# Routing pieces written at earlier places: tables of the second half one to two attention tiles up, the choice at the front of the first expert stage

## The chip, the cores and the metric

One NeuronCore of a Trainium2 chip runs the whole program as one launch. The metric is the device time of that launch in microseconds (us). The engines are TensorE (PE, matmuls; PEld are its weight loads), VectorE (DVE), ScalarE (ACT) and GpSimd (POOL); SyncE (SP) issues plain DMAs, POOL issues the indirect ones. Each engine works through its own list of instructions in order and waits on semaphores.

## The reference, cut to what matters

The input has 32 tiles of 128 tokens, each token 128 wide, and 77 context rows for each tile. Two layers follow each other, each with cross-attention and a mixture of experts. The part around the change is the first layer:

```python
x = x + tanh(g_xattn[0]) * L0_xattn(layernorm(x), ctx, ctx, ...)   # 16 heads, then an MLP of 512
x = x + tanh(g_ffn[0])   * L0_ffn(layernorm(x), ...)
# L0_ffn: 64 experts in 8 groups; 8 experts of the 4 best groups for each token
scores = sigmoid(x @ gate_w.T)
choice = scores + gate_bias            # group score: sum of the 2 best of a group; 4 groups stay
_, topk_idx = top_k(masked, 8)
rw = 2.5 * scores[topk_idx] / sum      # written into a (tokens, 64) table
out = sum_e rw[:, e] * (silu(x @ Wg[e].T) * (x @ Wu[e].T)) @ Wd[e].T + shared(x)
```

The second layer has a one-head attention with a sigmoid and 16 experts, all computed for all tokens.

## The kernel before, in words

The tokens are cut into two **chunks** of 16 tiles, and each chunk's routing into two **halves** of 8 tiles. The program order on every engine is written by hand: attention of chunk 0, its MLP (`ffn`), attention of chunk 1, its MLP, expert stage 0 (chunk 0), expert stage 1 (chunk 1), then the second layer as one stream.

**Attention** runs over the 16 tiles `b` of a chunk. For each tile PE does the transposes of the next inputs (L1790, L1791), queries and keys (L1796, L1801), `p` (L1817), `g` (L1824), `o` (L1834); ACT squares and copies; DVE normalises (L1302 to L1307) after the next tile's inputs (L1277, L1278). In chunk 1's attention DVE does one piece of chunk 0's routing behind each tile: `routing(n)` is called with n = the tile's number in the chunk.

**Routing of a half** is a chain: `choose` in nine parts (L1493 to L1537: the best groups, the eight best experts, `SELB` as a 0/1 table, `CSB` as its sums), then `ranks` and `total` on PE (L1773 to L1783, running counts, copied out by ACT L1083 and L1087), then on DVE `counts_a` or `counts_b`, `positions_of` and `rows_of_positions` (the last write of `POS` is L1632). `table_of_both` (L1610 to L1617) gives the list of experts for the slots. Only when `POS` of a half stands can POOL **scatter** its 8 tiles: 8 indirect DMAs for each tile (L966) write the tokens, sorted by expert, to memory. Half 0 is released by `t_rw`, half 1 again by `t_rw`.

**An expert stage** has 48 steps of four 128-row slots. In step `k` PE does a piece of the shared expert if `SHARED_AT` names the step (L2001, L2003, L2007; 32 pieces in stage 0), the transposes of `hT(k-1)` (L1970) and of the next slots `T(k+2)` (L1953), `gu(k+1)` (L1961) and `down(k-2)` (L1980). DVE does `h(k+1)` (L1658 to L1663), `y_out(k-2)` (L1671) and, in stage 0, a piece of chunk 1's routing by a table of step numbers (`COUNTS_A`, `CHOOSE_AT`, `TOTAL_AT`, ...). SP loads slots (L863) and stores results (L867), each in its place in SP's list. At the front of a stage SP's list is:

```python
for i in range(2):
    sp.wait_ge(p_sc[i], 16 * TOPK * (TC // 2) * (c + 1))   # all scatters of the chunk have landed
...
if c == 0:
    sp.wait_ge(m_o, B // G)                                # PE's last matmul of the MLP
```

so that no slot of stage `c` is loaded before its chunk's whole scatter has landed; for stage 1 these waits stand behind the seven last stores of stage 0. POOL's list is scatter of chunk 0, scatter of chunk 1, gather of chunk 0 (L985, which waits for all stores of stage 0), gather of chunk 1. Scatter 0 and the gathers are also held back to the pace of the stage that they run beside.

Of the kernel before, what the change touches and what calls it, by code (L numbers as in the profile page):

```python
# [47 lines left out]
TC = B // CHUNKS  # L48
G = 4
# [49 lines left out]
def build(nc, a):  # L99
    one = lambda i: bass.ds(i, 1)  # L100
    ctx = ExitStack()
    with ctx:
# [145 lines left out]
        NRK = 4  # L248
# [748 lines left out]
        def _(act):  # L997
# [4 lines left out]
            def attention(c, begin=False):  # L1002
# [55 lines left out]
                for b in range(lo, hi - 1):  # L1058
                    out2(a_qt, a_qte, QT[b % 2], b)
                    q_sq(b + 1)  # L1060
                    out2(a_p, a_pe, PB, b)
                    roots(b + 1, 0)
                    k_sq(b + 1)
                    if c:
                        if b == lo:
                            total_out(c - 1, 0, 7)
                        if b == lo + T_RANKS:
                            ranks_out(c - 1, 1)
                        if b == lo + T_TOTAL:
                            total_out(c - 1, 1, 7)  # L1070
                    g_out(b, 0)
                    g_out(b, 1)
                    if b + 2 < hi:
                        qk_in(b + 2)
                    roots(b + 1, 1)
# [118 lines left out]
        def _(dve):  # L1194
# [75 lines left out]
            def attention(c, begin=False):  # L1270
# [67 lines left out]
                def routing(n):  # L1338
                    if n == 0:
                        counts_a(c - 1)  # L1340
                    elif n == 1:
                        positions_of(0)
                    elif n == 2:
                        rows_of_positions(c - 1, 0, 2 * G)
                        choose(c - 1, 1, (0,))
                    elif n == 3:
                        choose(c - 1, 1, (1, 2))
                    elif n == 4:
                        choose(c - 1, 1, (3, 4))
                    elif n == 5:  # L1350
                        choose(c - 1, 1, (5,))
                    elif n == 6:
                        choose(c - 1, 1, (6,))
                    elif n == 7:
                        choose(c - 1, 1, (7, 8))
                    elif n == 8:
                        chosen_scores(c - 1, 0)
                    elif n == 9:
                        counts_b(c - 1, 0)
                        counts_b(c - 1, 1)  # L1360
                    elif n == 10:
                        positions_of(1, 0)
                        positions_of(1, 1)
                    elif n == 11:
                        positions_of(1, 2)
                        rows_of_positions(c - 1, 2 * G, TC)
                    elif n == 12:
                        table_of_both(c - 1, 0)
                        table_of_both(c - 1, 1)
                    elif n == 13:  # L1370
                        chosen_scores(c - 1, 1)

                def body(b, first=False, last=False):
# [275 lines left out]
            def experts(c):  # L1649
# [23 lines left out]

                last = CHUNKS - 1
                if not c:
                    choose(last, 0, (5,))

                def routing(k):
                    if k == -1:
                        choose(last, 0, (6,))  # L1680
                    elif k == 0:
                        choose(last, 0, (7, 8))
                    elif k == 1:
                        dve.wait_ge(m_z, B // G)
                        tile_stats(slice(2 * G, TC), part=0)
                    elif k == 2:
                        tile_stats(slice(2 * G, TC), part=1)
                    elif k == COUNTS_A:
                        counts_a(last)
                    elif k == COUNTS_A + 1:  # L1690
                        positions_of(0)
                    elif k == COUNTS_A + 2:
                        rows_of_positions(last, 0, 2 * G)
                    elif k == COUNTS_A + 3:
                        dve.wait_ge(p_sc[1], 16 * TOPK * (TC // 2) * last)
                        routed_z(last, 2)
                    elif k == COUNTS_A + 4:
                        routed_z(last, 3)
                    elif 0 <= k - CHOOSE_AT < 9:
                        choose(last, 1, (k - CHOOSE_AT,))  # L1700
                    elif k in (TOTAL_AT + 1, TOTAL_AT + 2):
                        counts_b(last, k - TOTAL_AT - 1)
                    elif k in (TOTAL_AT + 3, TOTAL_AT + 4, TOTAL_AT + 5):
                        positions_of(1, k - TOTAL_AT - 3)
                    elif k == TOTAL_AT + 6:
                        rows_of_positions(last, 2 * G, TC)
                    elif k in (TOTAL_AT + 7, TOTAL_AT + 8):
                        table_of_both(last, k - TOTAL_AT - 7)
                    elif k in (TOTAL_AT + 9, TOTAL_AT + 10):
                        chosen_scores(last, k - TOTAL_AT - 9)  # L1710
                if c:
                    dve.wait_ge(r_x, B // G)
                    start = (c - 1) * TC
# [47 lines left out]
        def _(pe):  # L1761
# [23 lines left out]
            def attention(c, begin=False):  # L1785
# [73 lines left out]
                for b in range(lo, hi - 1):  # L1859
# [17 lines left out]
                    if c and b in (lo + 1, lo + T_RANKS, lo + T_TOTAL):  # L1877
                        pe.wait_ge(t_rout, {lo + 1: 2, lo + T_RANKS: 3, lo + T_TOTAL: 4}[b])
                    if b > lo:
                        o(b - 1)  # L1880
                qT(hi - 1)
# [62 lines left out]
            def experts(c):  # L1944
# [39 lines left out]
                def shared(g, j):  # L1984
                    if j == 0:
                        pe.wait_ge(r_x, g)
                        if g == 0:
                            pe.wait_ge(t_rout, NRK + 2)
                        if g == 1:
                            pe.wait_ge(t_s, 2 * CHUNKS)  # L1990
                        if g == 3:
# [20 lines left out]
                for k in range(-2, SS + 2):  # L2012
# [22 lines left out]
                        total(7, GC // 2)  # L2035
                    elif k in ROWS_AT:
                        if k == ROWS_AT[0]:
                            pe.wait_ge(r_x, 1)
                        else:
                            pe.wait_ge(r_te, B // G - 1)  # L2040
                        rows(B // G - 2 + ROWS_AT.index(k), 7)
                    elif k == LOGITS_AT:
                        logits(2 * CHUNKS - 1, 7)
                    elif k == RANKS_AT:
                        pe.wait_ge(r_x, 3)
# [85 lines left out]
```

## Time and profile before

| | us |
|---|---|
| three runs | 1163.65, 1167.57, 1169.84 (median 1167.57) |
| the profiled execution | 1165.01, its span 1163.2 |
| PE busy in the span | 1058.2 (91%) |
| DVE busy | 842.2 (72%) |
| ACT, POOL busy | 622.2, 515.6 |

The span runs from the first to the last instruction of the profile; 1.8 us of the execution lie around it. Times within the span are counted from its start. An engine's idle time is given in brackets behind the row that ended it, with what released it. A released load or store counts from its issue, and a row of the chain of waits tells which work ended last at that moment.

### The profile page before, as it was taken

How to read it: one execution, taken by the hardware profiler on the slowest of the kernel's cores; microseconds unless marked ns; L12 is line 12 of the kernel's file. 1: busy time of each engine (PE TensorE's matmuls, PEld its weight loads, DVE VectorE, ACT ScalarE, POOL GpSimd, SP SyncE). 2: the span in 40 equal slices, each digit the busy share in tenths (PEclk: the TensorE clock that was granted, in tenths of full speed). 3: DMA queues.
4: the chain of work that ended last, by engine and by line, in shares of the span. 5: the costliest groups of instructions: out<-in, count | busy, mean ns of one | idle time of the engine just before them, and what ended most of it. 6: DMA issues, size and time to landing. Idle time of an engine off the chain costs nothing.

```text
span 1163.2 us, 21134 instructions
## 1 busy us (share of the span) xinstructions
PE 1058.2 (91%) x6888; PEld 806.2 (69%) x6888; DVE 842.2 (72%) x2832; ACT 622.2 (53%) x1080; POOL 515.6 (44%) x520
## 2 busy tenths in 40 slices
PE   4999998959999988699999968998989999998998
PEld 2566665635566656588888858997976666766776
DVE  4987776777998966575665434878785988989743
ACT  2656664436566545245443424554536666765775
POOL 0000000000677477247727777777745777771000
PEclk9999999969999999799998988999989999999999
DMA  9999200000111034245544746775655554564332
GB/s 272 315 287 321 110 1 1 1 0 1 44 51 50 30 88 115 88 156 177 188 134 136 223 163 203 219 223 182 195 190 174 169 206 149 166 209 169 116 132 80
DMA packets 105620, 166.77 MB, mean 143 GB/s; under 512 B 13604, under 2 KB 64836, under 8 KB 100870
## 3 DMA queue, kind: packets, MB, share of 16 engines
q1 hardware_dynamic: 89003, 131.84, 34.8%
q0 software_dynamic: 16512, 33.59, 9.8%
q8 instruction: 59, 0.97, 0.4%
q14 instruction: 46, 0.38, 0.1%
HBM read 95.91 MB, written 69.47 MB: 142 GB/s over the span
## 4 chain that ended last, share of the span: by engine, by line
PE 57%; DVE 22%; issue 7%; POOL 6%; DMA 3%; ACT 3%; SPq 0%; POOLq 0%; DVEq 0%; ACTq 0%
PE PS L1961 8%; PE PS L1980 6%; PE PS L735 6%; PE PS L723 5%; POOL sorted_rows L966 5%; PE PS L1953 3%; PE PS L1824 3%; PE PS L1801 3%; PE PS L1970 3%; PE PS L1834 3%; PE PS L1796 3%; PE PS L1817 3%; PE PS L2007 2%; DVE sb_A L560 2%; DVE sb_N L1302 2%
## 5 line engine op out<-in xcount | busy, mean ns | idle before, releaser
L966 POOL DMA_INDIRECT sorted_rows<-sb_XR,sb_POS x256 | 253.8, 991 | 438.8 <-DVE sb_POS L1632 359.6
L985 POOL DMA_INDIRECT sb_Y<-sorted_out,sb_POS x256 | 259.4, 1013 | 98.8 <-issue 66.1
L735 PEld LDWEIGHTS PS<-sb_RT,sb_A 128*128 128x128 f32 x1024 | 131.4, 191 | 76.5 <-issue 41.7
L735 PE MATMUL PS<-sb_RT,sb_A 128*128 128x128 f32 x1024 | 137.1, 277 | 8.2 <-DVE sb_A L560 7.9
L1961 PE MATMUL PS<-sb_WGU,sb_A 128*128 x768 | 136.2, 321 | 0.0
L1671 DVE TENSOR_TENSOR sb_A<-PS,sb_A 128x512 f32<-128x512 f32 x96 | 66.3, 691 | 90.2 <-PE PS L1980 88.6
L1961 PEld LDWEIGHTS PS<-sb_WGU,sb_A 128*128 128x128 f32 x768 | 120.4, 197 | 0.0
L1980 PE MATMUL PS<-sb_RW,sb_A 88*128 x768 | 106.0, 282 | 14.1 <-DVE sb_A L1671 13.8
L560 DVE SCALAR_TENSOR_TENSOR sb_A<-sb_A,sb_RW 128x512 f32<-128x512 f32 x124 | 85.0, 690 | 44.6 <-ACT sb_A L411 41.9
L411 ACT ACTIVATE sb_A<-sb_A 128x512 f32<-128x512 f32 x128 | 91.6, 717 | 45.7 <-DVE sb_A L560 45.6
L723 PE MATMUL PS<-sb_WGU,sb_RT 128*128 128x512 f32 x224 | 115.1, 596 | 0.0
L1134 ACT ACTIVATE sb_A<-PS 128x512 f32<-128x512 f32 x96 | 57.3, 597 | 104.3 <-PE PS L1953 103.1
L1980 PEld LDWEIGHTS PS<-sb_RW,sb_A 88*128 88x128 f32 x768 | 99.6, 197 | 17.8 <-issue 17.8
L405 ACT ACTIVATE sb_A<-PS,sb_A 128x512 f32<-128x512 f32 x128 | 87.2, 681 | 36.7 <-PE PS L723 36.4
L1302 DVE TENSOR_REDUCE sb_N<-sb_A 128x16 f32<-128x1024 f32 x64 | 77.5, 1211 | 11.3 <-ACT sb_A L1018 11.3
L1953 PE MATMUL PS<-sb_CON,sb_A 128*128 128x128 f32 x384 | 61.2, 285 | 22.1 <-issue 11.8
L1307 DVE TENSOR_TENSOR sb_A<-PS,sb_RN 128x1024 f32<-128x1024 f32 x64 | 78.2, 1222 | 2.2
L1031 ACT ACTIVATE sb_A<-PS 128x1024 f32<-128x1024 f32 x48 | 49.2, 1024 | 48.9 <-PE PS L1817 28.4
L1824 PEld LDWEIGHTS PS<-sb_AW,sb_A 128*64 128x64 f32 x1024 | 55.2, 137 | 26.5 <-ACT sb_A L1031 16.7
L1824 PE MATMUL PS<-sb_AW,sb_A 128*64 128x128 f32 x1024 | 63.0, 276 | 2.2 <-ACT sb_A L1031 2.2
L1953 PEld LDWEIGHTS PS<-sb_CON,sb_A 128*128 128x128 f32 x384 | 47.6, 148 | 23.3 <-issue 23.1
L1146 ACT ACTIVATE sb_A<-PS 88x512 f32<-88x512 f32 x96 | 56.1, 584 | 6.5 <-PE PS L1970 6.5
(320 smaller groups left out, 1919.2 us busy)
## 6 DMA issues: line engine op xcount, KB each, us to landing
sb_RW<-routing SPq DMA_DIRECT2D x31, 1024.0 KB, 7.9
sorted_rows<-sb_RT SPq DMA_DIRECT2D x2, 12288.0 KB, 78.4
sb_A<-sorted_rows SPq DMA_DIRECT2D x96, 256.0 KB
sorted_out<-sb_A SPq DMA_DIRECT2D x96, 256.0 KB
sb_WGU<-in_wgu SPq DMA_DIRECT2D x1, 5664.0 KB, 61.1
sorted_rows<-sb_XR,sb_POS POOLq DMA_INDIRECT x256
sb_Y<-sorted_out,sb_POS POOLq DMA_INDIRECT x256
sb_RW<-in_wd SPq DMA_DIRECT2D x1, 2816.0 KB
```

Of the source, the lines that this page charges most:

```text
L405: nc.scalar.activation(HM[j % 4], bank(j % 4), ACT.Relu, scale=-1.0, bias=CAP[:, j % E1:j % E1 + 1]).then_inc(l_hm, 1)
L411: nc.scalar.activation(SG[j % 2], HM[j % 4], ACT.Silu, scale=-ALPHA, bias=CAP[:, E1:E1 + 1]).then_inc(l_sg, 1)
L560: v.scalar_tensor_tensor(SX[k % 4], SG[k % 2], (LIMIT + 1.0) / ALPHA, weights, ALU.mult, ALU.mult).then_inc(l_sx, 1)
L723: mm(bank(j % 4), W1E[:, j % E1, :], tt(j // E1), start=True, stop=True).then_inc(l_h, 1)
L735: ins = mm(PS[:, 4 + g % 2, t * D:(t + 1) * D], SX[k % 4][:, t * P:(t + 1) * P], W2E[:, e, :], start=False, stop=(e == E1 - 1 and t == G - 1))
L966: pool.indirect_dma_start(out=xs[c], in_=XR[:, t, :], in_offset=None, out_offset=bass.IndirectOffsetOnAxis(ap=POS[:, b * TOPK + k:b * TOPK ...
L985: pool.indirect_dma_start(out=GBUF[r][:, k * D:(k + 1) * D], out_offset=None, in_=ys[c], in_offset=bass.IndirectOffsetOnAxis(ap=POS[:, b * ...
L1302: v.tensor_reduce(N2[0:n, h], squares.rearrange("p (h d) -> p h d", h=H), AX_X, ALU.add).then_inc(a_n2, 1)
L1824: ins = mm(PS[r:r + DH, 5 + h // 8, (h // 2 % 4) * D:(h // 2 % 4 + 1) * D], PB[:, h * DH:(h + 1) * DH], WH[:, h, :], start=True, stop=True)
L1953: ins = nc.tensor.transpose(PS[:, 0, t * P:(t + 1) * P], XB[i % 4][:, t, :], ID)
L1961: ins = mm(gu_bank[i % 2][:, t, 0:1 + 2 * EI], EXT[i % 2][:, t * P:(t + 1) * P], WGU[:, e[t], :], start=True, stop=True)
L1980: ins = mm(PS[:, 6, t * D:(t + 1) * D], EHT[i % 2][:, t * P:(t + 1) * P], WD[:, e[t], :], start=True, stop=True)
```

## The change

The pieces keep their code; they are called at other places.

- In chunk 1's attention, `routing(n)` does `counts_a` and `positions_of(0)` both at n = 0, so that half 0's rows come at n = 1 and no longer 2; the parts of `choose` for half 1 are packed so that they end at n = 6 and no longer 7; `ranks` of half 1 is at tile 7 and no longer 8 and `total` in the same tile, behind `g`, and no longer in tile 9; the tables of half 1 follow at n = 7 to 9 and no longer 9 to 11.
- In expert stage 0, the parts 5 to 8 of `choose` for half 0 of chunk 1 all stand ahead of the first step; `ranks`, `total`, `counts_a` and what follows come one to two steps sooner; `choose` for half 1 starts at step 11 and no longer 12, its tables are ready at step 25 and no longer 29. The shared expert's pieces move from steps 4 to 7, 12 to 19 and 24 to 43 to steps 11 to 18 and 22 to 45.

```diff
-        RANKS_A, TOTAL_A, COUNTS_A = 1, 2, 3
-        ROWS_AT, LOGITS_AT, CHOOSE_AT = (8, 9), 10, 12
-        RANKS_AT, TOTAL_AT = 22, 23
-        SHARED_AT = [*range(4, 8), *range(12, 20), *range(24, 44)]
-        T_RANKS, T_TOTAL = 8, 9
+        RANKS_A, TOTAL_A, COUNTS_A = 0, 1, 1
+        ROWS_AT, LOGITS_AT, CHOOSE_AT = (7, 8), 9, 11
+        RANKS_AT, TOTAL_AT = 20, 21
+        SHARED_AT = [*range(11, 19), *range(22, 46)]
+        T_RANKS = 7
...
                     if n == 0:
                         counts_a(c - 1)
+                        positions_of(0)
                     elif n == 1:
-                        positions_of(0)
-                    elif n == 2:
                         rows_of_positions(c - 1, 0, 2 * G)
                         choose(c - 1, 1, (0,))
...
-                    if c and b == lo + T_TOTAL:
-                        pe.wait_ge(a_y, b)
+                    g(b)
+                    if c and b == lo + T_RANKS:
                         pe.wait_ge(t_rout, 3)
                         total(7, GC)
-                    g(b)
...
                 if not c:
-                    choose(last, 0, (5,))
+                    choose(last, 0, range(5, 9))
...
-                    elif k == TOTAL_AT + 6:
+                    elif k == TOTAL_AT + 4:
                         rows_of_positions(last, 2 * G, TC)
```

DVE, behind the first tile of chunk 1's attention: the last rows of `counts_a`, then, before, the next tile's inputs (L1277).

```order
L1566 TENSOR_TENSOR sb_NT<-sb_RT,sb_NT 128x64
L1567 TENSOR_SCALAR sb_RT<-sb_NT 128x64
L1277 TENSOR_SCALAR sb_ZT<-sb_X,sb_STX 128x128
L1278 TENSOR_SCALAR sb_RW<-sb_RW,sb_STX 77x128
L1290 SCALAR_TENSOR_TENSOR sb_Y<-sb_X,sb_STX,sb_ROWS 128x128
```

The same place after the change (lines from here on stand two lower in the changed file):

```order
L1564 TENSOR_TENSOR sb_NT<-sb_RT,sb_NT 128x64
L1565 TENSOR_SCALAR sb_RT<-sb_NT 128x64
L1592 TENSOR_TENSOR sb_RT<-sb_RT 128x512
L1596 TENSOR_TENSOR sb_RT<-sb_RT,sb_SELB 128x512
L1598 MAX sb_RT<-sb_RT 128x8 x8
L1277 TENSOR_SCALAR sb_ZT<-sb_X,sb_STX 128x128
L1278 TENSOR_SCALAR sb_RW<-sb_RW,sb_STX 77x128
```

The three rows of `positions_of(0)` now stand between `counts_a` and the inputs that PE transposes next.

DVE at the front of expert stage 0, before: part 5 of `choose` (L1520, L1522), then `h(0)`, part 6 (L1526), `h(1)`, and part 7 from L1529.

```order
L1520 TENSOR_TENSOR sb_RT<-sb_RT 128x512
L1522 MAX sb_RT<-sb_RT 128x8 x8
L1658 TENSOR_TENSOR sb_A<-sb_A,PS 128x352
L1659 TENSOR_SCALAR sb_A<-PS 128x4
L1660 RECIPROCAL sb_A<-sb_A 128x4
L1663 SCALAR_TENSOR_TENSOR sb_A<-sb_A 128x4
L1526 MATCH_REPLACE sb_RT<-sb_RT 128x64 x8
L1658 TENSOR_TENSOR sb_EX<-sb_EX,PS 128x352
L1659 TENSOR_SCALAR sb_A<-PS 128x4
L1660 RECIPROCAL sb_A<-sb_A 128x4
L1663 SCALAR_TENSOR_TENSOR sb_A<-sb_EX,sb_A 128x4
L1529 TENSOR_SCALAR sb_SELB<-sb_RT 128x512
```

After, at the same place:

```order
L1518 TENSOR_TENSOR sb_RT<-sb_RT 128x512
L1520 MAX sb_RT<-sb_RT 128x8 x8
L1524 MATCH_REPLACE sb_RT<-sb_RT 128x64 x8
L1527 TENSOR_SCALAR sb_SELB<-sb_RT 128x512
L1528 TENSOR_TENSOR sb_RT<-sb_SELB 128x256
L1530 TENSOR_TENSOR sb_RT<-sb_RT 128x128
L1532 CAST sb_CSB<-sb_RT 128x64
L1535 TENSOR_TENSOR sb_CSB<-sb_CSB,sb_RT 128x64
L1656 TENSOR_TENSOR sb_A<-sb_A,PS 128x352
```

All of `choose` now stands ahead of `h(0)` (L1656 in the changed file).

PE in chunk 1's attention, before: the end of `ranks` (L1777), `g`, `o`, a tile's start, and `total` (L1783) ahead of the next tile's `g`.

```order
L1777 MATMUL PS<-sb_SELB,sb_ONB 128x64
L1824 MATMUL PS<-sb_AW,sb_A 64x128 x16
L1834 MATMUL PS<-sb_RW 128x128 x8
L1809 MATMUL PS<-sb_CON,sb_A 128x128 x8
L1796 MATMUL PS<-sb_AW,sb_RW 128x512 x2
L1817 MATMUL PS<-sb_A,sb_RW 128x512 x2
L1790 MATMUL PS<-sb_CON,sb_ZT 128x128
L1791 MATMUL PS<-sb_CON,sb_RW 128x77
L1801 MATMUL PS<-sb_AW,sb_RW 77x512 x2
L1783 MATMUL PS<-sb_CSB,sb_ONB 128x64
L1824 MATMUL PS<-sb_AW,sb_A 64x128 x16
```

After, one tile sooner:

```order
L1775 MATMUL PS<-sb_SELB,sb_ONB 128x64
L1822 MATMUL PS<-sb_AW,sb_A 64x128 x16
L1781 MATMUL PS<-sb_CSB,sb_ONB 128x64
L1832 MATMUL PS<-sb_A 128x128 x8
L1807 MATMUL PS<-sb_CON,sb_A 128x128 x8
```

`total` moved to between `g` and `o` of the tile that does `ranks`; ACT copies it out behind that tile's two copies of `g`, and `o` (L1832) waits for that copy. SP's list of DMAs and POOL's are the same row by row.

## Rows read from the trace of the kernel before

**Rows 1.** Page of the profile, first line.

```profile
span 1163.2 us, 21134 instructions
```

**Rows 2.** Chain of waits, end of stage 0 and start of stage 1: start, us, what.

```profile
689.80 11.78 issue
701.58 1.10 PE PS L1953 x4
```

**Rows 3.** Chain of waits, start of expert stage 0.

```profile
472.74 2.46 DMA sorted_rows<-sb_XR,sb_POS
...
475.27 2.63 DMA sb_A<-sorted_rows
...
478.03 1.10 PE PS L1953 x4
```

**Rows 4.** POOL in order of time: start, us, line, [idle before, releaser].

```profile
293.46 1.42 POOL L966 DMA_INDIRECT sorted_rows<-sb_XR,sb_POS  x1 [293.01 <-DVE sb_POS L1632]
...
390.33 0.96 POOL L966 DMA_INDIRECT sorted_rows<-sb_XR,sb_POS  x1 [11.54 <-DVE sb_POS L1632]
...
507.84 1.28 POOL L966 DMA_INDIRECT sorted_rows<-sb_XR,sb_POS  x1 [33.90 <-DVE sb_POS L1632]
...
610.50 1.28 POOL L966 DMA_INDIRECT sorted_rows<-sb_XR,sb_POS  x1 [21.15 <-DVE sb_POS L1632]
...
694.53 0.96 POOL L966 DMA_INDIRECT sorted_rows<-sb_XR,sb_POS  x1 [0.31 <-issue]
```

**Rows 5.** SP's queue in order of time, end of stage 0.

```profile
675.70 15.18 SPq L867 DMA_DIRECT2D sorted_out<-sb_A  x7
696.83 0.33 SPq L872 DMA_DIRECT2D sb_AW<-in_ctxT  x1
...
697.63 12.35 SPq L863 DMA_DIRECT2D sb_A<-sorted_rows  x8
```

**Rows 6.** PE in order of time: a tile's transposes, and the MLP's end.

```profile
274.12 0.33 PE L1790 MATMUL PS<-sb_CON,sb_ZT 128*128 128x128 f32 x1
...
465.49 3.81 PE L1920 MATMUL PS<-sb_W,sb_A 128*128 128x128 f32 x32 [1.85 <-ACT sb_A L1108]
```

**Rows 7.** DVE in order of time, chunk 1's attention: routing pieces and next inputs.

```profile
271.98 0.18 DVE L1562 TENSOR_SCALAR sb_RT<-sb_NT 128x64 uint32<-128x64 f32 x1
...
273.47 0.35 DVE L1277 TENSOR_SCALAR sb_ZT<-sb_X,sb_STX 128x128 f32<-128x128 f32 x1
...
281.20 0.68 DVE L1594 TENSOR_TENSOR sb_RT<-sb_RT 128x512 f32<-128x512 f32 x1
...
283.78 0.35 DVE L1277 TENSOR_SCALAR sb_ZT<-sb_X,sb_STX 128x128 f32<-128x128 f32 x1
...
343.75 0.41 DVE L1529 TENSOR_SCALAR sb_SELB<-sb_RT 128x512 bf16<-128x512 f32 x1
...
364.69 0.18 DVE L1573 TENSOR_SCALAR sb_RT<-sb_NT 128x64 f32<-128x64 f32 x1
```

**Rows 8.** PE's waits by releaser in 478 to 692: total us, times, longest.

```profile
PE PS L2003 <- DVE sb_ZT L1718: 1.7, 3, 1.1
PE PS L1773 <- DVE sb_CSB L1537: 1.2, 1, 1.2
```

**Rows 9.** POOL's gathers in stage 1, and DVE's use of tile 7.

```profile
695.80 1.00 POOL L985 DMA_INDIRECT sb_Y<-sorted_out,sb_POS  x1 [0.30 <-issue]
...
775.82 0.94 POOL L985 DMA_INDIRECT sb_Y<-sorted_out,sb_POS  x1 [0.30 <-PE PS L1953]
...
782.10 0.68 DVE L1639 TENSOR_TENSOR sb_Y<-sb_Y 128x512 f32<-128x512 f32 x1
```

**Rows 10.** Busy time of windows: us, PE, PEld, DVE, ACT, POOL, PEclk, DMA, GB/s.

```profile
480.00:488.00 8.00, 8.00 (x40) 7.75 (x40) 3.76 (x25) 4.47 (x7) 0.00 (x0) 0.67 0.34 103
632.00:640.00 8.00, 8.00 (x32) 6.92 (x33) 1.23 (x2) 1.54 (x3) 6.08 (x7) 0.57 0.30 93
704.00:712.00 8.00, 7.95 (x49) 7.62 (x48) 2.52 (x11) 3.71 (x8) 5.97 (x7) 0.80 0.65 179
```

More of the change, by code:

```diff
@@ L1675, in experts @@
                 if not c:
-                    choose(last, 0, (5,))
+                    choose(last, 0, range(5, 9))
                 def routing(k):
[L1679 to L1683, printed above, removed]
+                    if k == 0:
                         dve.wait_ge(m_z, B // G)
                         tile_stats(slice(2 * G, TC), part=0)
-                    elif k == 2:
-                        tile_stats(slice(2 * G, TC), part=1)
                     elif k == COUNTS_A:
@@ L1694, in routing @@
                     elif k == COUNTS_A + 3:
+                        tile_stats(slice(2 * G, TC), part=1)
+                    elif k == COUNTS_A + 4:
                         dve.wait_ge(p_sc[1], 16 * TOPK * (TC // 2) * last)
                         routed_z(last, 2)
-                    elif k == COUNTS_A + 4:
+                    elif k == COUNTS_A + 5:
                         routed_z(last, 3)
@@ L1700, in routing @@
                         choose(last, 1, (k - CHOOSE_AT,))
[L1701 to L1704, printed above, removed]
-                    elif k == TOTAL_AT + 6:
+                    elif k == TOTAL_AT + 1:
+                        counts_b(last, 0)
+                        counts_b(last, 1)
+                    elif k == TOTAL_AT + 2:
+                        positions_of(1, 0)
+                        positions_of(1, 1)
+                    elif k == TOTAL_AT + 3:
+                        positions_of(1, 2)
+                    elif k == TOTAL_AT + 4:
                         rows_of_positions(last, 2 * G, TC)
+                    elif k in (TOTAL_AT + 5, TOTAL_AT + 6):
+                        table_of_both(last, k - TOTAL_AT - 5)
                     elif k in (TOTAL_AT + 7, TOTAL_AT + 8):
-                        table_of_both(last, k - TOTAL_AT - 7)
-                    elif k in (TOTAL_AT + 9, TOTAL_AT + 10):
-                        chosen_scores(last, k - TOTAL_AT - 9)
+                        chosen_scores(last, k - TOTAL_AT - 7)
                 if c:
@@ L1871, in attention @@
                         ranks(c - 1, 1)
-                    if c and b == lo + T_TOTAL:
-                        pe.wait_ge(a_y, b)
+                    g(b)
+                    if c and b == lo + T_RANKS:
                         pe.wait_ge(t_rout, 3)
                         total(7, GC)
-                    g(b)
-                    if c and b in (lo + 1, lo + T_RANKS, lo + T_TOTAL):
-                        pe.wait_ge(t_rout, {lo + 1: 2, lo + T_RANKS: 3, lo + T_TOTAL: 4}[b])
+                        pe.wait_ge(t_rout, 4)
+                    if c and b == lo + 1:
+                        pe.wait_ge(t_rout, 2)
                     if b > lo:
@@ L1987, in shared @@
                         if g == 0:
-                            pe.wait_ge(t_rout, NRK + 2)
-                        if g == 1:
                             pe.wait_ge(t_s, 2 * CHUNKS)
-                        if g == 3:
+                        if g == 2:
                             pe.wait_ge(t_rout, NRK + 4)
@@ L2037, in experts @@
                         if k == ROWS_AT[0]:
-                            pe.wait_ge(r_x, 1)
+                            pe.wait_ge(t_rout, NRK + 2)
                         else:
@@ L2044, in experts @@
                     elif k == RANKS_AT:
-                        pe.wait_ge(r_x, 3)
+                        pe.wait_ge(r_x, 2)
                         ranks(CHUNKS - 1, 1)
```

26 lines of the change are left out of this document (12 added, 14 removed).

## The prediction, made before the changed kernel ran

> **What bounds the kernel now.** I read the page first, then the chain of waits, then each engine's list at the two places where the chain leaves PE. The page says that PE is busy for 91% of the span, so what can be won are the places where it stands. The chain has two large ones that belong to the routing. At the end of expert stage 0 PE stands for 11.78 us [rows 2]; at its start the chain goes through a scatter and a load: the last scatter of chunk 0 has landed at 475.20 (472.74 + 2.46), the first load is issued at 475.27, and PE begins at 478.03 [rows 3], though the MLP before it ended at 465.49 + 3.81 = 469.30 [rows 6]. So PE is idle for 8.7 us there.
>
> POOL's list shows why both scatters end late. The first half of scatter 0 starts at 293.46, the second at 390.33 after 11.54 us without its table; scatter 1 starts at 507.84, its second half at 610.50 after 21.15 us of waiting, and its last issue is at 694.53 [rows 4]. SP then issues the first load of stage 1 at 697.63 [rows 5]. Once a half has its table it runs back to back: 390.33 to 475.20 is 84.9 us, 293.46 to 390.33 without the wait is 85.3 us. A table that is ready sooner moves the scatter's end by as much. What the change is worth is how much of that reaches PE.
>
> **Part 1, attention: what is late next.** Half 0's rows come one tile sooner, half 1's tables two. The three pieces from `counts_b` to `POS` take 390.33 - 364.69 = 25.6 us and begin behind the ninth tile now; they will begin where part 7 of `choose` stands today, at 343.75 [rows 7], plus what the attention loses before. With 2.5 us for that (below) and 1 us for the new order on PE, half 1 is ready at 343.75 + 3.5 + 25.6 = 373 and the scatter ends at about 373 + 84.9 = 458, 17 us sooner. But SP also waits for the MLP's last matmul, today at 469.30. So the load is released by the MLP, not by POOL, and of 17 us only 475.27 - 469.4 = 5.9 can arrive.
>
> The attention itself pays for the packing. In chunk 1 DVE sets the pace of the tiles with a large piece. Behind the first tile it does `counts_a` from 271.98 to 273.47, and PE takes the inputs that follow at 274.12 without having waited for them [rows 6, 7]: there is no slack. `positions_of(0)`, 281.20 to 283.78 [rows 7], is now put in front of these inputs: 2.58 us, and PE stands for about 2.5. Behind later tiles the same pieces stand one or two places earlier, and their sum is unchanged, so I take nothing there. At tile 7 `o` waits for ACT's copy of `total`, which stands behind two copies of `g`; I put that wait at about 1 us, mostly made good in the two later tiles that lose their piece. Behind the wait stand `o`, the next `qT`, and with them DVE's next tile. I take 2.5 us for the attention, bounds 0 (DVE catches up, as nothing is added) and 4.5 (tile 0, tile 7, and 1 us of uneven tiles). The MLP then ends at 471.8 and PE begins stage 0 at 471.8 + 0.1 + (478.03 - 475.27) = 474.7: a gain of 3.4 us, bounds 1.4 and 5.9.
>
> **Part 2, inside stage 0.** PE waits 1.2 us for `CSB` at step 1 and 1.7 us in three places for DVE's shared piece [rows 8]. Parts 6 to 8 now run while PE loads, so the first wait goes; the longest of the others (1.1 us) has no shared piece left in steps 4 to 7. Against it, steps 22 to 25 hold routing pieces of DVE that had two more steps to spread over, beside shared ones. The number of instructions is the same on every engine, and the shared pieces cost what they cost wherever they stand. I take 1.2 + 1.1 - 0.8 = 1.5 us gained; bounds are 3 gained and 1 lost.
>
> **Part 3, between the stages.** Half 1's table of chunk 1 comes 4 steps sooner. 48 steps between 478.03 and 689.80 make 4.4 us a step, so the scatter ends some 17 us sooner, far ahead of the stage's end. What is late next is SP's own list: the waits for the scatter stand behind the seven last stores, whose last is issued by 675.70 + 15.18 = 690.88 [rows 5]. From the released wait to the first load SP needs 697.63 - 696.83 = 0.80 for two context loads. So the load goes out at 691.7 and not 697.63: 5.9 us gained, and PE's 11.8 us of standing become 5.9. The load took 701.58 - 697.63 = 3.95 us here and 2.76 at the start of stage 0; I keep 3.95 (bounds 5.0 and 7.1 gained).
>
> **The gather** of chunk 0 stands behind scatter 1 on POOL and starts at 695.80 [rows 9]. It also needs the stage's last store; 690.88 plus 2.63 (a load of the same size [rows 3]) is 693.5. It wins 2.3 us where PE wins 5.9, so it starts 3.6 us later within stage 1. Tile 7's last gather is off POOL at 776.76 and DVE takes it at 782.10 [rows 9]: 5.3 us of room become 1.7. A scatter lands 2.46 us after its start [rows 3], and its row on POOL is 0.96 to 1.28 us long [rows 4], so it lands 1.2 to 1.5 us after the row's end; that leaves some 0.4 us of room, and 0.5 us of loss for tiles nearby; bounds 0 and 3. The Trainium skill (Perfetto Trace Analysis, section "DMA Instruction — SWDGE (GPSIMD)") says that such a row ends when the descriptors are made and not when the data have moved. By the rows taken alone the loss would be 0, by that rule about 0.5; the landing above agrees with it.
>
> **Sum.** -3.4 - 1.5 - 5.9 + 0.5 = -10.3 us; the bounds taken together -16 and -2.4. The profiled execution took 1165.01, of which 1.8 lie around its span [rows 1], so it would take 1154.7. The median of the runs stands 2.6 above it; counted from there it is 1157.3. I take 1156.
>
> **TensorE's clock.** After both waits the granted clock was at its lower level, 1.2 GHz: a share of 0.67 in 480 to 488 and 0.80 in 704 to 712 are 5.3 and 3.2 us of half speed once PE had begun again, and it also fell within stage 0 without a long wait, 0.57 in 632 to 640, 6.9 us [rows 10]. The sum leaves these stretches as they are.
>
> **Rivals.**
> *The clock stays up (0.13).* With waits of 2.9 and 5.9 us and not 8.7 and 11.8, PE could keep 2.4 GHz. The half-speed work, 478.03 to 485.3 and 701.58 to 707.2, would then take half the time: 3.6 and 2.8 us more gained, 1149 to 1150. Against it: it fell in 632 to 640 while PE was busy all 8 us. The Trainium skill (TensorE: Matmul & The Clock Gate, section "Part 1: The HAM clock gate (the "warmup" mystery)") says that half rate is the state of rest and that activity releases it; by it shorter waits should leave more at full rate, but the row just named does not bear it out alone.
> *Packing eats the gain (0.20).* If DVE's uneven tiles cost 5.9 us, the MLP's end eats all of part 1, and the gather lags its full 3: -1.5 - 5.9 + 3 = -4.4 us, 1162 to 1163. For it: DVE has no slack in the packed tiles; against it: the total of pieces is unchanged, and tiles 12 and 13 become empty.
> *Slower (0.05).* PE's new waits (2.5 us behind tile 0, smaller ones in the packed tiles and steps 22 to 25) each let the clock fall as at 632. One such stretch costs 6.9 / 2 = 3.4 us; the gain of 10.3 is used up by three, and from the fifth on the kernel is slower by more than 0.5%: 1172 or above. For it: the fall at 632; against it: PE's waits for DVE in stage 0 are 2.9 us in all now [rows 8], and the change takes the longest of them away.
>
> **How the numbers follow.** The sum has 0.62. A measurement of this kernel tells about 0.5% (5.8 us) from no change. The sum's own range, 1151 to 1161, lies mostly beyond that; with the clock's case faster has 0.71, the packing case and the sum's short end give 0.24 for the same, 0.05 stays for slower. The range for 8 in 10 takes in the clock's case and most of the packing one: 1148 to 1163.
>
> **What would show it.** In the new trace: POOL has no wait, or one of under 3 us, between the halves of scatter 0, which ends near 458; the chain at the start of stage 0 goes through the MLP and SP, not POOL; PE waits about 2.5 us for the first tile's inputs and none for `CSB` in stage 0; between the stages PE stands near 6 us, released by a load behind SP's last store; gathers start some 2 us after that store. I would be wrong if the MLP ended more than 4 us later than 469.3, if the gather put new waits of DVE into stage 1, or if PE's clock fell in new places.

## The result, and the profile after

The changed kernel takes 1158.79 us (median of 20 runs, 1151.2 to 1163.67) against 1168.1 us (20 runs, 1163.65 to 1175.95): a ratio of 0.9911 (of the means), with a 95% interval of 0.9895 to 0.9928. It is faster by 9.3 us at the medians, and by 8 to 12 us by the interval. Its profiled execution took 1156.29 us, its span is 1154.5.

The page's first line, against [rows 1], and the chain of waits at the two places of [rows 2] and [rows 3] (start, length, what):

```profile
span 1154.5 us, 21128 instructions
```

```profile
472.79 3.82 PE PS L1918 x32
476.61 0.02 issue
476.63 0.03 SPq L870
476.65 0.05 issue
476.70 2.59 DMA sb_A<-sorted_rows
479.29 0.14 issue
479.43 0.66 PE PS L1951 x2
...
683.67 2.07 PE PS L1978 x8
685.74 5.90 issue
691.63 1.10 PE PS L1951 x4
```

POOL is gone from the first. The MLP's last matmuls end at 476.61, SP issues the load at 476.70, and PE stands 2.8 us where it stood 8.7. Between the stages it stands 5.90 where it stood 11.78. POOL's list, the rows that answer to [rows 4] and the first of [rows 9] (idle time ahead of a row in brackets):

```profile
290.51 1.42 POOL L966 DMA_INDIRECT sorted_rows<-sb_XR,sb_POS  x1 [290.06 <-DVE sb_POS L1630]
...
377.87 0.96 POOL L966 DMA_INDIRECT sorted_rows<-sb_XR,sb_POS  x1 [1.97 <-DVE sb_POS L1630]
...
460.09 0.96 POOL L966 DMA_INDIRECT sorted_rows<-sb_XR,sb_POS  x1 [0.31 <-issue]
500.07 0.95 POOL L966 DMA_INDIRECT sorted_rows<-sb_XR,sb_POS  x1 [39.02 <-DVE sb_POS L1630]
...
590.36 0.95 POOL L966 DMA_INDIRECT sorted_rows<-sb_XR,sb_POS  x1 [8.35 <-DVE sb_POS L1630]
...
671.48 0.96 POOL L966 DMA_INDIRECT sorted_rows<-sb_XR,sb_POS  x1 [0.30 <-issue]
689.32 1.00 POOL L985 DMA_INDIRECT sb_Y<-sorted_out,sb_POS  x1 [16.88 <-DMA sorted_out<-sb_A]
```

Scatter 0 waits 1.97 us for its second half (11.54 before), scatter 1 8.35 us (21.15 before) and has its last row at 671.48, 18 us ahead of the gather's first. SP's list at that place, against [rows 5]:

```profile
666.59 20.22 SPq L867 DMA_DIRECT2D sorted_out<-sb_A  x7
686.91 0.38 SPq L872 DMA_DIRECT2D sb_AW<-in_ctxT  x1
687.33 0.40 SPq L873 DMA_DIRECT2D sb_AW<-in_ctx  x1
687.77 12.23 SPq L863 DMA_DIRECT2D sb_A<-sorted_rows  x8
```

The waits for the scatter hold SP for nothing now: the load is issued 0.96 us after the last store (666.59 + 20.22 = 686.81). PE's list in chunk 1's attention, against [rows 6] (the last row is tile 7's `o`):

```profile
270.46 1.97 PE L1822 MATMUL PS<-sb_AW,sb_A 128*64 128x128 f32 x32
...
280.24 0.33 PE L1788 MATMUL PS<-sb_CON,sb_ZT 128*128 128x128 f32 x1 [2.51 <-DVE sb_RW L1278]
280.40 0.23 PE L1789 MATMUL PS<-sb_CON,sb_RW 77*128 77x77 f32 x1
280.47 3.31 PE L1799 MATMUL PS<-sb_AW,sb_RW 128*77 128x512 f32 x4
283.71 2.18 PE L1822 MATMUL PS<-sb_AW,sb_A 128*64 128x128 f32 x32
...
350.06 1.16 PE L1832 MATMUL PS<-sb_A 128*128 128x128 f32 x8 [0.68 <-ACT sb_NT L1087]
```

The windows that answer to [rows 10], and the one behind tile 0 (the granted clock is the column behind POOL's):

```profile
280.00:288.00 8.00, 7.76 (x57) 5.02 (x58) 5.52 (x12) 3.19 (x7) 0.00 (x0) 0.79 0.00 0
480.00:488.00 8.00, 7.22 (x42) 6.70 (x41) 6.25 (x36) 4.46 (x7) 0.00 (x0) 0.65 0.56 160
592.00:600.00 8.00, 8.00 (x58) 7.07 (x56) 6.18 (x22) 4.28 (x8) 6.17 (x7) 1.00 0.61 181
632.00:640.00 8.00, 8.00 (x55) 7.03 (x55) 2.97 (x8) 3.09 (x6) 5.87 (x8) 1.00 0.58 180
688.00:696.00 8.00, 3.59 (x14) 3.25 (x15) 0.00 (x0) 1.19 (x2) 5.16 (x6) 0.50 0.83 239
```

The wait for the inputs is the 2.5 us that were forecast. Behind it the clock is at its lower level for a while: four matmuls of L1799 take 3.31 us where they took 1.88. Within stage 0 two stretches of before are not there: the one of [rows 10] (0.57 in 632 to 640), and this one:

```profile
592.00:600.00 8.00, 8.00 (x40) 6.68 (x41) 3.31 (x8) 1.51 (x3) 0.00 (x0) 0.79 0.21 67
```

The run cut at places that both kernels have, in us: the `g` that runs just before DVE's first routing piece (266.94 before, 270.46 after), PE's start and end of stage 0, its start of stage 1, and the first matmul of layer 2 (L723). A second profile of each kernel stands beside the first.

| stretch | before, twice | forecast | after, twice |
|---|---|---|---|
| to the `g` | 266.94, 268.69 | 0 | 270.46, 266.29 |
| `g` to stage 0 | 211.09, 211.18 | -3.4 | 208.97, 207.59 |
| of it, `g` to the MLP's end | 202.36, 202.24 | +2.5 | 206.14, 204.64 |
| stage 0 | 211.77, 211.93 | -1.5 | 206.31, 207.47 |
| standing behind it | 11.78, 12.40 | -5.9 | 5.90, 6.31 |
| stage 1, to L723 | 173.63, 173.11 | +0.5 | 174.64, 176.69 |
| rest of the span | 287.99, 288.09 | 0 | 288.23, 288.55 |

Against the first profile of before, the first of after has +3.5, -2.1, -5.5, -5.9, +1.0 and +0.2, in sum -8.7 (unrounded), and the second -0.7, -3.5, -4.3, -5.5, +3.1 and +0.6, in sum -10.3. What lies ahead of the `g` is older work, whose clock differs from run to run.

### The profile page after: what moved, and what is told of

The parts are those of the page before. It is cut to its first block, busy times and chain, and to the rows that moved or that the text cites. A ratio compares the mean times of both kernels' runs of the same rounds, so it can differ in the third digit from the quotient of the medians.

```text
span 1154.5 us, 21128 instructions
## 1 busy us (share of the span) xinstructions
PE 1057.5 (92%) x6888; PEld 804.1 (70%) x6888; DVE 841.8 (73%) x2832; ACT 621.9 (54%) x1080; POOL 513.5 (44%) x520
## 4 chain that ended last, share of the span: by engine, by line
PE 63%; DVE 23%; issue 5%; ACT 4%; DMA 3%; POOL 1%; SPq 0%; POOLq 0%; DVEq 0%; ACTq 0%
PE PS L1959 8%; PE PS L1978 6%; PE PS L735 6%; PE PS L723 5%; PE PS L1822 4%; PE PS L1799 4%; PE PS L1832 4%; PE PS L1794 3%; PE PS L1951 3%; PE PS L1815 3%; PE PS L1968 3%; PE PS L2003 2%; DVE sb_A L560 2%; PE PS L1918 2%; PE PS L1911 2%
## 5 line engine op out<-in xcount | busy, mean ns | idle before, releaser
L1978 PE MATMUL PS<-sb_RW,sb_A 88*128 x768 | 106.5, 283 | 13.7 <-DVE sb_A L1669 12.9
L723 PE MATMUL PS<-sb_WGU,sb_RT 128*128 128x512 f32 x224 | 115.1, 596 | 0.0
L1134 ACT ACTIVATE sb_A<-PS 128x512 f32<-128x512 f32 x96 | 57.3, 597 | 92.1 <-PE PS L1951 91.9
L1951 PE MATMUL PS<-sb_CON,sb_A 128*128 128x128 f32 x384 | 60.7, 283 | 10.3 <-issue 5.9
L1951 PEld LDWEIGHTS PS<-sb_CON,sb_A 128*128 128x128 f32 x384 | 47.2, 147 | 11.6 <-issue 10.3
```

What stands on the lines that cost most here:

```text
L723: mm(bank(j % 4), W1E[:, j % E1, :], tt(j // E1), start=True, stop=True).then_inc(l_h, 1)
L1951: ins = nc.tensor.transpose(PS[:, 0, t * P:(t + 1) * P], XB[i % 4][:, t, :], ID)
L1978: ins = mm(PS[:, 6, t * D:(t + 1) * D], EHT[i % 2][:, t * P:(t + 1) * P], WD[:, e[t], :], start=True, stop=True)
```

## The experiments

Ratios are to the kernel before, with the 95% interval; the runs stand in three sets on three chips, each with its own runs of the kernel before. Two numbers come back in them: **T**, from PE's start of stage 0 to its start of stage 1 (223.55 and 224.33 before, 212.20 and 213.78 after), and **M**, from the `g` to the MLP's end.

**The attention's part alone.** The kernel before with the new `routing(n)`, `T_RANKS = 7`, and `total` behind `g`.

> The kernel before with the attention's part of the change alone. Theory A (the prediction's): the MLP's end slips by 2.5 us, PE's standing ahead of stage 0 falls from 8.7 to 2.8 us, so 3.4 us are gained: ratio 0.9971. PE stands 11.8 us between the stages as before, since POOL still waits for the second table of chunk 1. Theory B (drawn from the changed kernel's trace): the packing costs 4.2 us from the first tile to the last, the MLP gives 0.4 back, and 5.9 come back ahead of stage 0: 2.1 us gained, ratio 0.998. If the half-speed stretches within stage 0 (5.1 us in the profile of before) come from the routing's places in stage 0, they are here too; if they come and go by themselves, they may stand elsewhere.

Measured: 1167.66 us (12 runs), ratio 0.9995 [0.9976, 1.0014]. No gain shows: theory A's ratio lies outside the interval, theory B's 0.998 just inside it. PE stands 2.93 us ahead of stage 0, 5.8 less than before, but M is 207.75, 5.4 more than before, so 0.4 us are left at the start of stage 0. More is lost further on in this profile (its run took 1170.31, 2.7 above the median), as PE's waits in stage 0 show (engine, line, releaser: us, times, longest):

```profile
PE PS L1951 <- DMA sb_A<-sorted_rows: 2.9, 1, 2.9
PE PS L1771 <- DVE sb_CSB L1535: 2.2, 1, 2.2
```

and POOL's list at scatter 1's second half:

```profile
613.09 1.28 POOL L966 DMA_INDIRECT sorted_rows<-sb_XR,sb_POS  x1 [24.63 <-DVE sb_POS L1630]
```

PE's wait for `CSB` at the front of stage 0 grew from 1.2 [rows 8] to 2.2, as `choose` still stood in the first steps and PE came sooner. In this profile the clock fell behind that wait and three more times in the stage, and POOL got scatter 1's table 136.7 us after stage 0's start (132.5 before). T became 228.6, so stage 1 began later than before.

**The stage's part alone.** The tables of step numbers, parts 5 to 8 ahead of the stage; the attention as before.

> The kernel before with the part in expert stage 0 alone; the attention's tiles as before. Theory A: 1.5 us gained within stage 0, 5.9 between the stages, 0.5 lost to the gather: -6.9 us, ratio 0.9941. Theory B: the stage's new order itself keeps TensorE's clock at its upper level there, and the gain within stage 0 is the 5.5 us that the traces show: -10.9 us, ratio 0.991; PE's granted clock is then 0.97 or above in every stretch between the first 8 us of stage 0 and its end. PE stands 8.7 us ahead of stage 0 (scatter 0 ends as before) and 5.9 between the stages under both.

Measured: 1157.4 us (6 runs), ratio 0.9919 [0.9893, 0.9946], the whole gain of the change within the interval. Stage 0 takes 206.54, PE stands 8.71 ahead of it and 6.73 behind it, T is 213.3. As theory B says, no half speed stands between the stage's front and its end. The interval just takes in theory A's ratio too; the trace goes with B. The attention's part adds nothing to be seen in the medians: the whole change took 1158.02 on the same chip (the second profile, below).

**The front of the first choice alone.** To the kernel before:

```diff
-                    choose(last, 0, (5,))
+                    choose(last, 0, range(5, 9))
...
-                    if k == -1:
-                        choose(last, 0, (6,))
-                    elif k == 0:
-                        choose(last, 0, (7, 8))
-                    elif k == 1:
+                    if k == 1:
```

> The kernel before with parts 5 to 8 of the first choice put ahead of stage 0 (DVE runs them while PE waits for its first load) and nothing else. Theory A (what stage 0 gained is the shorter waits): 1.2 us, the wait for CSB, is all that this part brings: 1167, ratio 0.999. Theory B (the clock's falls within stage 0 follow PE's short waits for the shared pieces and the routing, and the first wait starts the row of them): the stretches at half speed get fewer too, and 2 to 4 us are gained: ratio 0.997. If the falls hang on where the shared pieces stand, they stay where they were in the profile of before (behind 594 and 632 us), and the ratio stays at 0.999 to 1.

Measured: 1164.18 us (12 runs), ratio 0.998 [0.9963, 0.9996]. The interval holds both theories' ratios; the trace goes with B. The stage falls to 205.95, with no half speed at either place of before, though the shared pieces stand where they stood. The windows of the second profile of before:

```profile
592.00:600.00 8.00, 7.71 (x39) 6.42 (x38) 4.68 (x12) 2.05 (x5) 0.00 (x0) 0.79 0.35 108
632.00:640.00 8.00, 8.00 (x32) 6.67 (x32) 1.88 (x6) 1.08 (x2) 6.17 (x7) 0.63 0.36 115
```

The same windows of this kernel, in its one profile:

```profile
592.00:600.00 8.00, 7.72 (x48) 6.05 (x47) 4.83 (x11) 2.01 (x4) 0.00 (x0) 1.00 0.23 80
632.00:640.00 8.00, 8.00 (x55) 6.97 (x56) 2.51 (x7) 3.45 (x7) 6.17 (x7) 1.00 0.37 111
```

Its POOL list at scatter 1's second half, and PE's list between the stages:

```profile
610.10 1.28 POOL L966 DMA_INDIRECT sorted_rows<-sb_XR,sb_POS  x1 [19.30 <-DVE sb_POS L1632]
```

```profile
685.07 1.59 PE L1976 MATMUL PS<-sb_RW,sb_A 88*128 x8 [0.97 <-DVE sb_A L1671]
702.53 1.09 PE L1949 MATMUL PS<-sb_CON,sb_A 128*128 128x128 f32 x4 [15.88 <-issue]
```

PE's short waits ahead of the two places are the same in both kernels (0.29 and 0.44 us in the second profile of before, 0.28 and 0.44 here), so they do not make the clock fall by themselves. But of the stage's 5.8 us only 1.7 reach T (221.82): PE then stands 15.88 us and not 11.78. In this order scatter 1 sets T. From its second half's start to stage 1 it is 702.53 - 610.10 = 92.4 us here, 705.01 - 613.09 = 91.9 with the attention's part alone, and 701.58 - 610.50 = 91.1 before.

**The second table late again.** The changed kernel with counts, positions, tables and scores of half 1 four steps later in stage 0 (`TOTAL_AT + 1` to `+ 8` become `+ 5` to `+ 12`), nothing else.

> The changed kernel with DVE's pieces for the second table of chunk 1 (counts, positions, tables, scores) four steps later in stage 0, so that POOL gets it about 17 us later, where it stood before the change. Theory A (what the change brings in stage 0 and after it is that PE's start of stage 1 is no more set by scatter 1): the scatter's last rows are then issued at about 688.6 and landed at 691, SP sends the load 0.9 us later, and stage 1 starts near 216 us after stage 0's start (changed 212.2 and 213.8, before 223.6): 3 to 4 us slower than the changed kernel, ratio 0.994 to 0.995. Theory B (the gain is the clock's, by the new places of the shared pieces and of the first choice): these stay where they are, the ratio stays at 0.992 and any stretches at half speed within stage 0 are no more than in the changed kernel.

Measured: 1161.52 us (10 runs), ratio 0.9947 [0.9924, 0.9969], theory A's ratio; theory B's 0.992 lies just outside. One stretch at half speed stands in the stage (597 to 601), as in the changed kernel's second profile. The lateness goes from POOL's list (scatter 1's second half) through SP's (last stores, first context load) to PE's (start of stage 1):

```profile
605.14 0.96 POOL L966 DMA_INDIRECT sorted_rows<-sb_XR,sb_POS  x1 [28.37 <-DVE sb_POS L1630]
```

```profile
663.64 19.36 SPq L867 DMA_DIRECT2D sorted_out<-sb_A  x7
688.65 0.33 SPq L872 DMA_DIRECT2D sb_AW<-in_ctxT  x1
```

```profile
694.04 1.08 PE L1951 MATMUL PS<-sb_CON,sb_A 128*128 128x128 f32 x4 [12.11 <-issue]
```

SP stands again, from 683.00 (663.64 + 19.36) to 688.65. T is 219.60, more than the 216 expected, and the table stood 130.7 us after the stage's start (110.9 in the changed kernel), 20 us and not 17 later. Stage 1 gives some back: 173.57 us.

**The kernel before, a second profile.**

> The kernel before once more, for a second profile. If its stage 0 always loses the clock (in the first profile behind 594 and 632 us), it does so again and the stage takes 210 to 213 us; if the stretches come and go, none or one stands there and it takes 206 to 209. Under both, stage 1 starts 222 to 225 us after stage 0's start, since scatter 1 sets it: what the stage spares, PE then stands longer behind it.

Measured: span 1165.4, stage 0 in 211.93, T 224.33. Half speed stands at the same two places as in the first profile, 0.79 in 592 to 600 and 0.63 in 632 to 640 (shown above). The stretches came back in the same places, in two profiles out of two.

**The changed kernel, a second profile.**

> The changed kernel once more, for a second profile. If the even clock within stage 0 (no 8-us slice under 0.9 between 488 and 680 us) belongs to the change, it is there again, and stage 0 takes 206 us from its first matmul to its last; if the stretches at half speed come and go, one or two stand there now and it takes 208 to 212. The wait of 2.5 us for tile 0's inputs, the 2.8 us ahead of stage 0 and the 5.9 us between the stages are there again under both.

Measured: 1158.02 us (6 runs), ratio 0.9919 [0.9895, 0.9943]. One short stretch at half speed (596 to 600), stage 0 in 207.47. Of seven more profiles of kernels with the new stage, three show none between 488 and 680 (the loose front twice, the early loads), as the stage's part alone; one loses a little at 597 and one at its end, two fall twice (only tile 0 undone, and all three together), and their stages take 209.2 and 208.9.

**A loose front in the attention.** The changed kernel with the first pieces spread as before, and `T_RANKS = 8`; the second table stands one tile sooner than before and not two:

```diff
                     if n == 0:
                         counts_a(c - 1)
+                    elif n == 1:
                         positions_of(0)
-                    elif n == 1:
+                    elif n == 2:
                         rows_of_positions(c - 1, 0, 2 * G)
                         choose(c - 1, 1, (0,))
... (every later piece at n + 1)
```

> The changed kernel with the front of the second chunk's attention as loosely filled as before (the first counts behind tile 0, the first positions behind tile 1, and so on), so that the second table comes one tile later than in the changed kernel and one tile sooner than before. Theory A (what the packing of tile 0 costs comes from PE's wait of 2.5 us for its inputs): PE does not wait there, the tiles take 2.5 us less, scatter 0 ends still ahead of the MLP's end or within 3 us of it, and the time is 2 to 2.5 us under the changed kernel's. Theory B (the wait also lets the clock fall, 280 to 288 us): 4 us under it. Theory C (what is spared at the front comes back as a late scatter 0, or as the same DVE pieces one tile further on): within 1 us of the changed kernel.

> The changed kernel with the loosely filled front of the attention, once more. If its lead of 6.5 us over the changed kernel belongs to it, its ratio to before is again 0.985 to 0.988, and PE starts stage 0 some 205.6 us after the last V product of chunk 0's last tile (before 211.1, changed 207.6 to 209.0). If it was a draw of the clock, the ratio lies at 0.990 to 0.993.

Measured: 1151.49 us (5 runs), 0.9862 [0.984, 0.9885], and again 1152.21 us (6 runs), 0.9878 [0.9843, 0.9913]. This is the lowest median of the study. The first interval lies clear of the changed kernel's, taken on the same chip (0.9895 to 0.9943); the second, on another chip, overlaps it. PE's list shows no wait behind tile 0:

```profile
275.19 1.88 PE L1816 MATMUL PS<-sb_A,sb_RW 77*128 77x512 f32 x4
276.98 0.33 PE L1789 MATMUL PS<-sb_CON,sb_ZT 128*128 128x128 f32 x1
```

M is 202.62 and 202.66, as before the change, and stage 0 starts 205.58 us after the `g`. From the `g` to stage 1 it takes 418.7 and 418.2 us where the changed kernel takes 421.2 and 421.4: of some 6.5 us between the medians the traces show 3, and the rest is not explained.

**Only tile 0 undone.** `positions_of(0)` moves to n = 1, ahead of the rows and the first part of `choose`; all else as changed.

> The changed kernel with one edit: the first positions stand behind tile 1 again, not behind tile 0; every other piece stands where the change put it. Theory A (what the packing costs is tile 0's wait alone, 2.5 us and the clock that falls behind it): as fast as the loose front, 1151 to 1153, and no half-speed stretch at 270 to 290 us. Theory B (the denser filling of the later tiles costs its own share): between the changed kernel (1158) and the loose front (1151.5), at 1154 to 1156; PE's tiles 1 to 8 then take 1 to 3 us more than with the loose front.

Measured: 1155.66 us (7 runs), 0.9922 [0.9895, 0.9949]. In us this lies in theory B's range; by the ratio it is no faster than the changed kernel. But the cost is no share of each of the later tiles: in PE's list the wait only moved one tile on and grew.

```profile
285.77 0.47 PE L1788 MATMUL PS<-sb_CON,sb_ZT 128*128 128x128 f32 x1 [2.92 <-DVE sb_RW L1278]
```

M is 207.13 against the loose front's 202.6. In these kernels what costs is the sum of pieces in front of one tile's inputs, at the first tile as at the second.

**Loads among the last stores.** In SP's list of the changed kernel the two waits for scatter 1 and stage 1's first four loads (`next_load`) move from behind stage 0's last stores to among them; the two context loads stay behind the last store.

```diff
                 for i in range(SS - 7, SS):
                     store(i, i)
+                    if c == 0 and i == SS - 4:
+                        for h in range(2):
+                            sp.wait_ge(p_sc[h], 16 * TOPK * (TC // 2) * 2)
+                        next_load(0)
+                        next_load(1)
+                    if c == 0 and i in (SS - 3, SS - 2):
+                        next_load(i - SS + 5)
```

> The changed kernel, with SP's two waits for scatter 1, the two context loads and stage 1's first four loads put among the seven last stores of stage 0 (behind the fourth last, third last and second last). Theory A (PE's 5.9 to 6.7 us between the stages are now SP's order alone): PE goes from stage to stage within 1 us, and nothing else moves: 5 to 6 us under the changed kernel, ratio to before about 0.987. Theory B (the gather is next: it still starts some 2 us after the last store, now 5.9 us later within stage 1, and its room was down to a wait of 1.3 us): DVE waits for gathers throughout the first adds of stage 1, some 5 us come back there, and the time stays within 2 us of the changed kernel's, ratio 0.991.

Measured: 1157.68 us (6 runs), 0.9921 [0.9899, 0.9942]: no gain. PE goes straight on from stage to stage:

```profile
682.76 1.06 PE L1962 MATMUL PS<-sb_CON,sb_A 128*128 128x128 f32 x4
```

DVE's waits for gathered rows in stage 1, in this kernel:

```profile
DVE sb_Y L1648 <- DMA sb_Y<-sorted_out,sb_POS: 11.2, 5, 3.3
```

and in the changed one:

```profile
DVE sb_Y L1637 <- DMA sb_Y<-sorted_out,sb_POS: 1.3, 2, 1.1
```

Stage 1 takes 866.89 - 682.76 = 184.1 us in place of 174.6. In it PE stands 18.2 us and not 12.4, and the same 1232 matmuls are busy for 165.9 us and not 162.2. So theory B holds for the larger part (5.8 us of standing: behind SP's order the gather is next), and 3.7 us are slower matmuls.

**Adds one step later**, `n = k - 2` in place of `n = k - 1` in stage 1 (and the first of `EARLY_Z` 13 for 12), on the loose front; and **all three together**.

> The loosely filled front, and the adds of gathered rows one step later in stage 1; SP's list as in the changed kernel. If the adds' waits for gathers (1.5 us of DVE with the loose front) hold PE in stage 1, they go and 1 us is gained over the loose front: ratio 0.985. If a later add only moves DVE's work toward the stage's end, no difference from the loose front, or up to 1 us lost.

> The loosely filled front of the attention, the loads among the last stores, and the adds of gathered rows one step later in stage 1 (a step is about 3.6 us). If all three costs are what the traces say, their gains add: 1151.5 (the loose front alone) less 5.9 between the stages, with 0 to 1 us of waits left for gathers: 1146, ratio to before 0.981. If the clock gives part of it back (fewer or more stretches at half speed around the end of stage 0), 1143 to 1149. If stage 1 is bound by the gather whatever the steps, 1150 to 1152.

Measured: 1154.24 us (6 runs), 0.9902 [0.9868, 0.9936]; and 1151.55 us (7 runs, 1148.42 to 1162.45), 0.9895 [0.9859, 0.993]. Neither beats the loose front; the second time is the one expected if the gather bounds stage 1 whatever the steps. With the later adds DVE has no wait for gathers left, yet stage 1 takes 176.50. With all three, PE starts stage 1 at 684.98 without standing and needs 181.9 us for it, though DVE's waits for gathers are down to 4.3 us: moving the adds did not give the gather's lag back, and what else holds stage 1 there stays open.

## Why the prediction was right, and where its terms were not

The forecast, 1156 in 1148 to 1163, holds the median of 1158.79, and faster came true. The mechanism of part 3 came as worked out, and that of part 1 within its stretch. That the sum of -10.3 is so near to what was measured is in part luck. Stage 0 gained about three times what was forecast, as TensorE's clock stayed up in it; 3.5 us ahead of the `g` in the first profile, and 3.1 us in stage 1 in the second, took most of that back. Three things that the prediction named as signs of being wrong did come: the MLP's end lies over 4 us late in the first profile (476.61 against 469.30, of which 3.5 us arose ahead of the `g`), DVE waits for the gather in stage 1, and the clock fell in a new place, behind tile 0's inputs.

**Part 3 and SP's list**: POOL no longer sets the start, SP's order is next, and 5.9 us remain (5.90, 6.31). Taking that order away too gave no gain, as the gather was late next.

**Part 1**: the wait for tile 0's inputs is 2.51 us for 2.5, the one of `o` 0.68 for about 1, the load is released by the MLP, and PE stands 2.8 us. Against the `g` the MLP's end came 3.8 and 2.4 us later for 2.5. PE's standing on the way went from 12.3 to 14.5 us in both profiles, 2.2 us. The rest, 1.6 and 0.1, is busy time: the clock fell behind the wait in both (3.31 - 1.88 = 1.4 us in one row), but a fall in 428 to 444 that the other three profiles have is not in the second of after. The gain of 3.4 was 2.1 and 3.6 (211.09 less 208.97, 211.18 less 207.59). In the medians it does not show: by itself this part gives nothing (0.9995), and the stage's part without it is as fast as the whole change (1157.4 and 1158.02).

**Part 2** is the term that was mis-sized: "1.2 + 1.1 - 0.8 = 1.5 us gained" within stage 0. Measured are 5.5 and 4.3. The whole stage, before and after:

```profile
478.03:689.80 211.77, 204.72 (x1373) 180.12 (x1373) 124.24 (x444) 95.74 (x178) 121.15 (x126) 0.96 0.51 165
```

```profile
479.43:685.74 206.31, 200.28 (x1373) 175.95 (x1373) 126.18 (x456) 95.75 (x178) 125.61 (x130) 0.98 0.54 172
```

PE stands 211.77 - 204.72 = 7.05 us before and 206.31 - 200.28 = 6.03 after (6.01 in the second profile), so the waits gave 1.0 of the 1.5. The wait for `CSB` and the one of 1.1 us are gone, as forecast; but the other waits for DVE's routing and shared pieces, 1.2 us in sum before, are 2.4 now, nearly all in two rows where the routing is packed (L1999 and L2003 are L2003 and L2007 in the file of before):

```profile
575.68 1.11 PE L1999 MATMUL PS<-sb_Y,sb_SGW 128*112 128x512 f32 x2 [1.16 <-DVE sb_ZT L1716]
...
580.78 0.46 PE L2003 MATMUL PS<-sb_SDW,sb_ZT 128*128 128x128 f32 x2 [1.02 <-DVE sb_A L1719]
```

The larger part of the gain, 204.72 - 200.28 = 4.4 us (3.3 in the second profile), is busy time of the same 1373 matmuls at a higher granted clock, 0.98 for 0.96. "The sum leaves these stretches as they are" was the choice that cost it. A stretch at 0.57 and one at 0.79 of 8 us are (0.43 + 0.21) x 8 = 5.1 us of lost work; about 1 us of it came back at the stage's last matmuls (2.07 us for eight that took 1.15). Over whole runs the granted clock was 0.967 in the mean of the changed kernel's 20 runs and 0.962 to 0.963 in the three sets of before, though less standing counts in this too.

Both profiles of before have these stretches, and of ten profiles with the new stage only the two named have as much. Why the clock falls at those places is open: the stretches went with `CSB`'s wait alone, in one profile, but kernels without this wait had falls of their own.

Parts 2 and 3 add up, since in the changed kernel the stage ends last: T = stage + standing, 206.3 + 5.9 = 212.2 against 223.55, or -11.4, where the forecast had -7.4. Part 2 needs part 3, though: with the old tables scatter 1 set the start of stage 1, and 5.8 us spared in the stage came back as 4.1 more of standing behind it.

**The gather** starts 2.3 us ahead of PE in stage 1 (689.32, 691.63) where it started 5.8 ahead: 3.5 us later, for 3.6 forecast. DVE waits for it 1.3 us, and 3.8 in the second profile, where it did not wait before. But PE does not stand longer in stage 1, 12.4 and 12.6 us (12.9 and 11.6 before). The stage takes 1.0 and 3.1 us longer because its 1232 matmuls are busy for 162.2 and 164.1 us (160.8 and 161.5 before), the second at a granted clock of 0.93 for 0.95. So the 0.5 us put on the gather are not seen.

**The rivals.** The clock did not stay up behind the two waits: 0.65 in 480 to 488, and 0.50 in 688 to 696, where stage 1 starts. It stayed up within the stage, which no rival had forecast. Packing ate a part of what part 1 won ahead of stage 0 (3.8 and 2.4 of 5.9 us), and the loose front shows that this could be had back.

Behind the wait at 280.24 the matmuls ran at the lower level, and at 632 to 640 before PE did so while it was busy for all 8.00 us, at a granted 0.63 in the second profile, behind a wait of 0.44 us. The Trainium skill (TensorE: Matmul & The Clock Gate, section "Part 1: The HAM clock gate (the "warmup" mystery)") has half rate as the state of rest that activity releases. The slow matmuls behind 280.24 agree with it. The stretch at 632 to 640 does not by that rule alone, and in that the measurement decides.

## What to carry to other kernels

Where two engines' lists end at one point, the later one sets it: find what is late next at that point, and count a stage's gain only if the stage ends last there (alone, 5.8 us spared in the stage gave 1.7). Before time is put down to waits, compare the busy time of the same instructions: most of the gain in stage 0 was the clock's. When background work is packed into a loop, the price is set by the fullest gap ahead of a critical input, not by the total; a table that needs to be early by 6 us should not be packed to be early by 17. Before a stretch at half speed is taken as a fixture, profile the same kernel twice and one with a neighbouring wait removed.

## What the runs showed of the hardware

TensorE's granted clock fell to 1.2 GHz in the midst of work, at the same two places of one program in two executions, for 3.4 and 6.9 us. Before, PE had waited 1.2 us some 105 and 143 us ahead of the falls (489.31); in the one profile of a kernel without that wait both were gone, although the short waits just ahead of the two places (0.28 and 0.44 us) were still there. That the longer wait causes the falls is not shown. A wait of 2.5 us among busy stretches (280.24, and one of 2.92 at 285.77) came with a stretch at half speed in each of the six profiles of kernels that had it.
